# A shuffle of probabilities in eight transfers of 128 pieces instead of sixteen of 32

## The edit

A shuffle is issued in two halves of four tiles (one batch each), each with a semaphore of its own and four transfers, one for each source group. A transfer takes 32 partitions with four pieces each and writes 128 partitions, 2 KB each. Piece k of row c lands on partition 4c+k rather than 32k+c; so the transpose of the keys multiplies by an identity with permuted columns, which puts the keys in an order that the shuffle undoes. The last pair, which isn't shuffled, meets its keys in the permuted order; for it four transfers copy `kv` into `kv_turned` with the rows in that order, in the space of `ctx_rows`, after the first shuffle. All transfers are SyncE's now.

```diff
 def landed(i):
-    return 16 * 16 * (i // 2 + 1)
+    return G * 16 * (i // 2 + 1)
...
+        kv_turned = ctx_rows
...
-        def spread_block(eng, i, g, k):
-            eng.dma_start(
-                spread[i % 2][k * BK:k * BK + BK, g, :, :, :].rearrange("c j l r -> c (j l r)"),
-                turned[i % 2][g * BK:g * BK + BK, k, :, :, :].rearrange("c j l r -> c (j l r)"))\
-               .then_inc(probs_spread[i % 2], 16)
...
-            def spread_probs(i):
-                sp.wait_ge(probs_turned, SLOTS * (i + 1))
-                if i >= 2:
+            def spread_probs(i, half):
+                tiles = slice(4 * half, 4 * half + 4)
+                sp.wait_ge(probs_turned, SLOTS * i + 2 * half + 2)
+                if i >= 2 and half == 0:
                     sp.wait_ge(long_made, contexts_count(i))
-                for g, k in BLOCKS[SHARED if i == SECOND else 0:]:
-                    spread_block(sp, i, g, k)
+                for g in range(G):
+                    sp.dma_start(spread[i % 2][:, g, tiles, :, :].rearrange("p j l r -> p (j l r)"),
+                                 turned[i % 2][g * BK:g * BK + BK, :, tiles, :, :].rearrange("c k j l r -> c k (j l r)"))\
+                      .then_inc(probs_spread[i % 2][half], 16)
...
             for i in range(LASTP):
-                spread_probs(i)
+                for half in range(2):
+                    spread_probs(i, half)
+                if i == 0:
+                    for b in range(B):
+                        sp.wait_ge(kv_made[b], 1)
+                    for k in range(G):
+                        sp.dma_start(kv_turned[k * BK:k * BK + BK, :, :], kv[k:P:G, :, 0:DC]).then_inc(kv_moved, 16)
...
             exponentials(u + 1)
-            act.wait_ge(probs_turned, SLOTS * LASTP)
-            act.wait_ge(long_made, contexts_count(SECOND))
-            for g, k in BLOCKS[:SHARED]:
-                spread_block(act, SECOND, g, k)
             exponentials(u + 2)
...
-                if i >= 2 and v % 2 == 0:
-                    dve.wait_ge(probs_spread[i % 2], landed(i - 2))
+                if i >= 2:
+                    dve.wait_ge(probs_spread[i % 2][v % 2], landed(i - 2))
...
-                    last = pe.transpose(key_bank[b][:, lt * P:lt * P + P], kv[:, b * LT + lt, :], ident[:])
+                    last = pe.transpose(key_bank[b][:, lt * P:lt * P + P], kv[:, b * LT + lt, :],
+                                        ident[:].rearrange("p (c k) -> p k c", k=G))
...
             def contexts(i):
-                pe.wait_ge(probs_spread[i % 2], landed(i))
                 pe.wait_ge(long_taken, contexts_count(i + 2) - 1)
                 for b in range(B):
+                    pe.wait_ge(probs_spread[i % 2][b], landed(i))
...
             def late_contexts(i, b):
+                if i == SECOND:
+                    pe.wait_ge(probs_spread[i % 2][b], landed(i))
                 if i == SECOND and b == 0:
-                    pe.wait_ge(probs_spread[i % 2], landed(i))
                     pe.wait_ge(exp_made, TILES * NP)
...
+                if i == LASTP:
+                    pe.wait_ge(kv_moved, 16 * G)
                 for lt in range(LT):
                     for h in range(2):
-                        columns = spread_columns(i, b, h, lt) if i == SECOND else probs_t[:, b, lt, h, :]
+                        if i == SECOND:
+                            rows, columns = kv[:, b * LT + lt, h * DC:h * DC + DC], spread_columns(i, b, h, lt)
+                        else:
+                            rows, columns = kv_turned[:, b * LT + lt, :], probs_t[:, b, lt, h, :]
```

More of the change, by code:

```diff
@@ L38 @@
 NATURAL = 3
-BLOCKS = ((0, 2), (2, 0), (1, 3), (3, 1), (0, 3), (2, 1), (1, 2), (3, 0),
-          (0, 0), (2, 2), (0, 1), (2, 3), (1, 0), (3, 2), (1, 1), (3, 3))
-SHARED = 5
 def values_count(i):
@@ L227, in xattn_ffn_kernel @@
         kv_made = [sem(f"kv_made{b}") for b in range(B)]
+        kv_moved = sem("kv_moved")
         k_transposed = sem("k_transposed")
@@ L239, in xattn_ffn_kernel @@
         probs_turned = sem("probs_turned")
-        probs_spread = [sem(f"probs_spread{k}") for k in range(2)]
+        probs_spread = [[sem(f"probs_spread{k}{half}") for half in range(2)] for k in range(2)]
         transposed = sem("transposed")
@@ L1120, in late_contexts @@
                     pe.wait_ge(probs_taken, TILES)
+                if i == LASTP:
+                    pe.wait_ge(kv_moved, 16 * G)
                 for lt in range(LT):
                     for h in range(2):
-                        columns = spread_columns(i, b, h, lt) if i == SECOND else probs_t[:, b, lt, h, :]
-                        last = pe.matmul(late_ctx_bank[i - SECOND][b][64 * h:64 * h + 64, 0:S],
-                                         kv[:, b * LT + lt, h * DC:h * DC + DC], columns,
+                        if i == SECOND:
+                            rows, columns = kv[:, b * LT + lt, h * DC:h * DC + DC], spread_columns(i, b, h, lt)
+                        else:
+                            rows, columns = kv_turned[:, b * LT + lt, :], probs_t[:, b, lt, h, :]
+                        last = pe.matmul(late_ctx_bank[i - SECOND][b][64 * h:64 * h + 64, 0:S], rows, columns,
                                          start=(lt == 0), stop=(lt == LT - 1))
```

## The program it belongs to

```python
# b, s, H, K = 2, 256, 16, 128; l = 512 keys, D_C = 64, R = 64
q_hk = (layernorm(x) @ Wq.T).reshape(b, s, H, K)
q_big = einsum('bshk,hkq->bshq', q_hk, w_kc_q)
kv_rope = kv_c * cos + rotate_half(kv_c) * sin
q_r = einsum('bshq,hqr->bhsr', q_big, W_qr)
k_r = einsum('bld,hdr->bhlr', kv_rope, W_kr)
attn = softmax(einsum('bhsr,bhlr->bhsl', q_r, k_r), axis=-1)
ctx_c = einsum('bhsl,bld->bhsd', attn, kv_rope)
out = einsum('bhsd,hkd->bshk', ctx_c, w_kc_kv).reshape(b, s, H * K) @ Wo.T
x = x + out
x = x + layernorm(x) @ weight(pweight, nweight, exps, mask_weight, scale).T + bias
```

## Baseline

| before | |
|---|---|
| time, median of 2 runs | 142.15 us (140.29 to 144.01) |
| the profiled execution: its time, its span | 140.22 us, 138.4 us |
| TensorE (PE) busy | 128.0 us, 93% |
| VectorE, ScalarE, GpSimd busy | 105.7, 75.6, 85.6 us |
| q1, SyncE's and most other transfers | 21.93 MB, 64.6% of 16 engines' span |
| `spread<-turned`, 107 issues of SyncE, 5 of ScalarE | 128 KB each, 3.5 and 3.7 us to landing |
| the chain that ended last, by engine | PE 41%, SPq 23%, DMA 11%, DVE 9%, POOL 6% |

### Profiler output for the unedited kernel

One profiled execution on the slowest core, in us unless ns is written; L12 is line 12 of the kernel. 1 busy time (PEld: TensorE's weight loads), 2 busy tenths in 40 slices (PEclk: granted clock), 3 DMA queues, 4 the chain that ended last, 5 costly groups with the idle time before them and its releaser, 6 DMA issues.

```text
span 138.4 us, 2576 instructions
## 1 busy us (share of the span) xinstructions
PE 128.0 (93%) x910; PEld 90.3 (65%) x910; DVE 105.7 (76%) x159; ACT 75.6 (55%) x192; POOL 85.6 (62%) x126
## 2 busy tenths in 40 slices
PE   7988889999789999999999999997998979999992
PEld 7776678568567666766676566674665666676771
DVE  0367826999999665996997999599689859996092
ACT  4152662768558463754838549875773493443110
POOL 7505972999999939196686957949484342005040
PEclk9999999999999999999999999999999999999999
DMA  4999669999879979888899999999995993000004
GB/s 110 250 280 198 99 105 213 314 181 188 226 199 251 240 187 207 263 188 224 204 265 256 233 211 261 238 256 251 245 265 140 244 250 78 5 0 0 0 0 152
DMA packets 25356, 25.87 MB, mean 187 GB/s; under 512 B 16864, under 2 KB 20576, under 8 KB 25344
## 3 DMA queue, kind: packets, MB, share of 16 engines
q1 hardware_dynamic: 22976, 21.93, 64.6%
q0 software_dynamic: 1456, 2.77, 8.7%
q10 hardware_dynamic: 912, 1.02, 2.8%
HBM read 10.50 MB, written 0.52 MB: 80 GB/s over the span
## 4 chain that ended last, share of the span: by engine, by line
PE 41%; SPq 23%; DMA 11%; DVE 9%; POOL 6%; ACT 3%; ACTq 3%; issue 2%
SPq L276 14%; PE ctxb L986 11%; PE score L970 7%; DMA bulk<-in_L_xattn_w_kc_q_dram 6%; PE proj L996 6%; DMA spread<-turned 5%; DVE turned L669 4%; PE score L1124 4%; POOL probs L388 4%; DVE neg_max L653 3%; PE ctxb L941 3%; ACTq L276 3%; POOL wo L380 2%; SPq L305 2%; SPq L284 2%; PE foldb L921 2%
## 5 line engine op out<-in xcount | busy, mean ns | idle before, releaser
L388 POOL TENSOR_SCALAR probs<-probs,row_inv 128x512 f32<-128x512 f32 x64 | 45.6, 847 | 25.4 <-DVE row_inv L659 25.3
L450 ACT ACTIVATE probs<-score,neg_max 128x512 f32<-128x512 f32 x64 | 43.2, 686 | 31.0 <-DVE neg_max L653 31.0
L653 DVE TENSOR_REDUCE neg_max<-score 128x2 f32<-128x1024 f32 x32 | 37.6, 1216 | 11.1 <-PE score L970 11.1
L970 PE MATMUL score<-k_t,q_t 64*128 64x256 f32 x256 | 32.7, 391 | 1.7 <-ACT probs L450 1.6
L669 DVE STREAM_TRANSPOSE turned<-probs 128x1024 f32<-128x1024 f32 x28 | 33.1, 1218 | 0.1
L380 POOL DMA_DIRECT2D wo<-in_L_xattn_Wo_dram x32 | 29.9, 1189 | 0.0
L970 PEld LDWEIGHTS score<-k_t,q_t 64*128 64x128 f32 x256 | 23.2, 186 | 9.0 <-ACT probs L450 3.7
L986 PE MATMUL ctxb<-spread,kv 128*64 128x256 f32 x192 | 22.0, 382 | 1.5 <-DMA spread<-turned 1.4
L986 PEld LDWEIGHTS ctxb<-spread,kv 128*64 128x64 f32 x192 | 13.2, 137 | 9.9 <-DMA spread<-turned 3.5
L941 PE MATMUL ctxb<-hq_t,m 128*128 128x512 f32 x28 | 13.7, 611 | 0.0
L450 ACT ACTIVATION_READ_ACCUMULATOR probs<-score,neg_max 128x1 f32 x64 | 13.0, 203 | 0.0
(11 more groups left out here) (144 smaller groups left out, 148.4 us busy)
## 6 DMA issues: line engine op xcount, KB each, us to landing
spread<-turned SPq DMA_DIRECT2D x107, 128.0 KB, 3.5
wo<-in_L_xattn_Wo_dram POOLq DMA_DIRECT2D x32, 64.0 KB, 4.1
wq<-in_L_xattn_Wq_dram SPq DMA_DIRECT2D x1, 1280.0 KB, 11.3
bulk<-in_L_ffn_pweight_dram SPq DMA_DIRECT2D x2, 512.0 KB, 5.2
bulk<-in_L_ffn_nweight_dram SPq DMA_DIRECT2D x2, 512.0 KB, 5.5
bulk<-in_L_xattn_w_kc_q_dram SPq DMA_DIRECT2D x4, 192.0 KB, 6.7
spread<-turned ACTq DMA_DIRECT2D x5, 128.0 KB, 3.7
wq<-in_L_xattn_Wq_dram SPq DMA_DIRECT2D x1, 512.0 KB, 9.0
```

The lines of the kernel that those rows point to most:

```text
L388: pool.tensor_scalar(p, p, row_inv[:, j:j + 1], 1.0, ALU.mult, ALU.mult).then_inc(norm_made, 1)
L450: act.activation(probs[:, j, :], score[u % 2][:, h, :], ACT.Exp, bias=neg_max[:, j:j + 1], accum_out=row_sum[:, j:j + 1]).then_inc(exp_mad ...
L653: dve.tensor_reduce(neg_max[:, j:j + 2], score[u % 2][:], axis=AX, op=ALU.max, negate=True)\
L970: product = pe.matmul(score[u % 2][:, h, half * S:half * S + S], q_t[rows, i % 2, b, tt * P:tt * P + P], k_t[rows, b, half * S:half * S + ...
```

## On the chip

The edit saved 2.2% of the run time.

| | before | after |
|---|---|---|
| time, median of 10 and 11 runs | 141.2 us (139.23 to 146.53) | 137.13 us (136.53 to 139.69) |
| ratio, 95% interval | | 0.978 (0.974 to 0.983): 3.1 us less |
| the profiled execution: its time, its span | 140.22 us, 138.4 us | 136.71 us, 134.9 us |
| PE busy | 128.0 us, 93% | 127.8 us, 95% |
| q1, after with ScalarE's five transfers and the moves of the keys | 21.93 MB, 64.6% of 16 engines' span | 22.84 MB, 68.4% |

Some executions of either kernel took over 1.5% longer than its fastest, many of them at a lower granted clock of TensorE; the ratios leave these out, so a median can lie further off than its ratio says.

What follows compares the result with a forecast made beforehand. TensorE, running in program order, was taken to bound the kernel's middle; waits of 1.4 + 0.9 = 2.3 us off 140.22 gave 137.9, put at 138.2 us as part might become other waits, range 136.0 to 141.0.

Steps and rivals of the forecast that it cites:

- What bounds the kernel: Middle of the kernel, 81 to 95 us: TensorE bounds it, busy 13.39 of 14 us; the shuffle is only just in time.
- The waits named: TensorE's waits: 1.4 us in three at the contexts for a shuffle's last block, 0.9 us for ScalarE before the late projection.
- Why the rows are there in time: At the contexts: a shuffle's first half starts when four tiles are turned, some 6 us earlier, taking away 1.4 us.
- The prediction's sum: Off TensorE's end: 1.4 us of context waits plus 0.9 us for ScalarE, 2.3 us from 140.22 us, giving 137.9.
- Four issues of about 0.6 us after the last turn: End of each shuffle: some 2.5 us and a landing, where sixteen issues took 10.94 us and a landing.
- The four moves of the turned keys fall behind the first shuffle: After the first shuffle: the four moves of the turned keys come behind it; no time was put on them.
- No loss of rate: DMA queues: pieces halve to 2 KB at the same bytes; 236 GB/s with mostly shorter pieces, 239 with the shuffles.
- way to the other side: Shuffles: 2 KB pieces a fifth slower, 13.1 us against 11.68, five pairs wait 1.4 us each, about 145 us; slower 0.11.
- The permuted identity costs TensorE nothing: Transposes of the keys: multiplying by the permuted identity was expected to cost TensorE nothing visible.

## Looking back

### Why the prediction came near, and which steps of it missed

The forecast was 138.2 us, 2.0 to 2.3 us less; measured were 137.13 us, 3.1 us less by the ratio of 0.978.

- **What bounds the kernel** was read rightly: TensorE, in program order, so that its waits for the shuffle and for ScalarE come off the end. The waits named, 1.4 us at the contexts and 0.9 us before a projection, are gone from the trace.
- **Why the rows are there in time** was read in part. The prediction had them landed because the first half of a shuffle starts some 6 us earlier. It did start earlier, by 3.4 us (77.68 us after 81.09), as SyncE's queue was still issuing the shuffle before. With that, all eight transfers were there before the contexts at each of the three places where TensorE had waited (at 91.36 us, for one, with the contexts at 93.58); with the same transfers in the run with the identity copied, they were there in each of the first six pairs. What the prediction left out is the other use of the halves: each batch's contexts wait for their own four transfers alone. With the early start alone undone the kernel took 137.19 us, the same, though the second four landed 0.15 to 0.5 us after the contexts had begun in five pairs, and 3.3 us after in the last shuffle. With the contexts also made to wait for all eight transfers it took 144.04 us.
- **The main cause of the result** is thus that the shuffle is cut in halves, so that TensorE no longer waits for a whole shuffle that starts only after its last tile: 1.8 us of the profile's 3.5 us. Waits for the own four suffice for that, as the 137.19 us show. That the early start alone would do nearly as well is an estimate from the landings and was not run. The prediction's sum only takes waits off the end, so it would have given the same time by either way, and that it came near does not tell them apart. The second cause, 1.05 us, is that ScalarE issues nothing of the shuffle.
- **"Four issues of about 0.6 us after the last turn"**: an issue took 1.03 us (median) and landed after 5.3 us, not 3.5; it carries 256 KB, and the DMA engines are 95% busy. The second half's issues also stand behind the first half's and began 2.0 us after the last turn. From there to the last landing 11.0 us passed (80.39 to 91.36 us), 14.2 before, where the forecast's numbers make 6 (2.5 and a landing of 3.5). From its first issue to its last landing a shuffle is hardly faster, 13.7 us after 14.2. This cost nothing, as the rows were there or the contexts did not wait for them.
- **"The four moves of the turned keys fall behind the first shuffle"** was put at no cost. They held SyncE's queue for 4.99 us, so the second pair's shuffle began at 45.57 us, where it had begun at 44.22, and its last transfer landed 1.4 us after the contexts had begun. TensorE did not wait, as the first batch's four were there: in this pair the separate waits did the work.
- **The sum was too small**: 1.4 us was put for the contexts, and TensorE's starts moved by 1.8 there; some of it stood only at the weight loads, as at 82.87 us in the trace before, where a load's wait of 0.48 us was no wait of its matmul and yet moved the start by 0.15. 0.9 was put for ScalarE, and 1.05 came. The rest of the profile's 3.5 us are 0.36 us ahead of the first shuffle, in the loads, and 0.3 us after the projection. Putting four transfers of the last shuffle back on ScalarE made TensorE wait 1.1 and 0.7 us, 1.6 us in time. The two parts are not independent: freeing ScalarE alone, with sixteen blocks, made the kernel before 2.5 us slower, as the late contexts then waited 3.1 us for the last shuffle.
- **"No loss of rate" with 2 KB pieces** held only in sum: 271 GB/s from 81 to 95 us after 239. With each transfer cut in two, as many issues as before and 2 KB pieces, it was 222 GB/s, and the kernel took 145.37 us. The wide transfers make up for what the smaller pieces cost. The prediction's way to the other side, that 2 KB pieces move a fifth slower and cost 145 us, agrees with that run in its time by luck: the rate fell by 7%, the issues of a shuffle took 12.2 us and not 13.1, and a wait of 2.3 us behind late weights and, in the profiled execution, a stretch at a lower granted clock are in that time too. The Trainium skill, "DMA: Bandwidth & Descriptors", section "Rules for kernel authors", says to coalesce many small transfers into one large one; the trace agrees, 271 against 222 GB/s with the same pieces.
- **"The permuted identity costs TensorE nothing"** missed: four transposes took 1.11 us, not 0.66, for each batch, and 0.66 again with the identity copied into consecutive columns; the time of that run, 136.82 us, is not clear of the changed kernel's. The Trainium skill, "SBUF — State Buffer", section "Door 1: The DMA port swizzle", says that accesses that move to a new 16-byte line each time pay for it; the identity is read in steps of four floats, 16 bytes, and the trace agrees.

### What to carry to other kernels

When a consumer waits for a large exchange that lands just in time, ask whether the exchange can start in parts and whether the consumer needs all of it to begin: here a semaphore for each part removed waits that the wide transfers alone did not, as they did not bring the whole exchange through sooner. Cutting into parts raised the number of transfers in one run here and lost more than the parts gave, so widen each transfer by as much as you cut. An issue moved to a compute engine is free only if that engine's next work isn't awaited; the time it holds the queue is the price. And look at the issuing queue: a part that is ready early starts early only if the queue is free.

### What the runs showed of the hardware

- More transfers for the same data took more time of the DMA engines. With 56 more issues for the same data pieces, q1 had 896 more packets (27,888 against 26,992), 16 for each issue, and its packets took 73.6% of 144.6 us against 68.4% of 134.9, 14.1 us more: 0.25 us of each of the 16 engines an issue. Runs with the same transfers as the changed kernel had 91.1 to 95.9 us where this one had 106.4, so this is a rough size; and as the smaller transfers read 16 partitions each and not 32, the number of transfers is not shown to be the whole of it.
- TensorE's granted clock fell right after some of its waits and not after others. In the run that gave ScalarE four issues back, TensorE idled twice between 108.4 and 111.6 us, for 0.73 and 1.11 us, and in the profiled execution its granted clock fell right after (the stretch and its length, then busy us of PE, PEld, DVE, ACT and POOL with instructions, granted clock, DMA share, GB/s):

```profile
108.00:110.00 2.00, 1.23 (x10) 0.82 (x9) 1.63 (x2) 1.74 (x5) 0.00 (x0) 1.00 0.91 171
110.00:112.00 2.00, 0.89 (x6) 0.63 (x6) 0.79 (x4) 2.00 (x7) 0.58 (x1) 1.00 0.55 129
112.00:114.00 2.00, 2.00 (x7) 1.62 (x6) 1.86 (x6) 0.99 (x3) 2.00 (x4) 0.54 0.00 0
114.00:116.00 2.00, 2.00 (x10) 1.31 (x11) 1.82 (x7) 0.28 (x1) 0.15 (x1) 0.60 0.00 0
```

  Most of the last two stretches is at the lower of the clock's two levels, 1.2 GHz; the projection of eight matmuls there took 3.25 us, where it took 1.89 us in the changed kernel at 2.4 GHz. In the kernel before with ScalarE freed alone the clock fell before the wait of 3.1 us was over:

```profile
116.00:127.00 11.00, 9.39 (x53) 5.98 (x54) 6.12 (x13) 3.04 (x6) 0.00 (x0) 0.69 0.07 15
```

  In the run with no halves in either place it stayed at 1.00 through waits of 2.45 and 2.35 us:

```profile
116.00:127.00 11.00, 8.40 (x66) 5.67 (x65) 8.63 (x18) 4.02 (x8) 0.00 (x0) 1.00 0.31 69
```

  So the length of one wait does not decide it, and what does is not shown.
